# Moving steps between engine queues and giving weight blocks slots of their own in a two-layer graph attention kernel

## The chip, the cores and the metric

One core of a Trainium2 chip runs the whole kernel. The metric is the time of one execution on the device in microseconds (us). Five engines work side by side, each in the order of its own queue: TensorE (PE in the rows; its weight loads PEld), VectorE (DVE), ScalarE (ACT), GpSimd (POOL) and SyncE (SP), which only issues transfers (DMA). ScalarE issues transfers as well. Engines tell each other of finished work by semaphores.

## The reference

For 128 graphs of 64 nodes and 768 features, in two layers:

```python
h = jnp.maximum(_layernorm(x, axis=-1), 0.0)
for l in range(2):
    u_left = jnp.einsum('bih,bjh->bij', h, h @ W_left[l].T) / sqrt(768)      # u_right with W_right
    u = u_left * upper(adj, diagonal included) + u_right * lower(adj)
    e = jnp.exp(u) * adj
    attention = e / (jnp.sum(e, axis=2, keepdims=True) + 1e-10)
    ctx = jnp.matmul(attention, h @ W_lin[l].T + b_lin[l])
    h = relu((ctx - mean) / (std + 0.001) * ln_a[l] + ln_b[l])
return x + h
```

## The kernel before

**Groups.** 16 groups of 8 graphs (512 rows, four tiles of 128) in each of two layers make 32 iterations, G = 0 to 31. Each iteration has two phases. The *product phase* forms h @ W_lin of group G out of 14 products of half matrices (HP p m: p is the pair of tiles, m the product; nine matmuls each), in a scheme that needs sums and differences of blocks, and in its course finishes the scores of G. The *M phase* forms h @ W_left and h @ W_right of group G + 1 (M 0 to M 11, 18 matmuls each), the scores out of them (S 0 to S 5, the last one in the next product phase) and the attention products (C 0 to C 3). Every fp32 operand is held as two parts, high and low: ScalarE copies the high part, VectorE or GpSimd subtracts it for the low part. One matrix product is three passes over these parts.

**Order.** All engines walk one list of steps (h_phase_steps, L87; m_phase_steps, L71; iteration_steps, L110; regions, L136) and each takes what concerns it, so the list is the order of every queue. The steps that matter here, with the engines that have a part in them:

- HP (TensorE); HK, copies of a product out of PSUM (ScalarE, L989); HA, sums of products (VectorE, L1111); HH and HL, the split of a finished block (ScalarE L1001, VectorE L1048).
- UC and U: the scores' halves are copied across (ScalarE, L1009) and joined, masked and summed (VectorE, L1151 to L1160). EX is the exponential (ScalarE, L1013), EM its mask (VectorE, L1164), EP two transfers that move it (issued by ScalarE, L906), ET its split (ScalarE L1016, VectorE L1048).
- RL t loads tile t of a later group, transposed in 32-wide pieces by four transfers (SP, L479); TX t turns it (VectorE, L1060); T t and TL t split it (ScalarE L911, VectorE L1048). M 0 waits for the last TL, of tile 2.
- SA, SY, SX, SL: sums of tiles for the products (GpSimd L670 and L710, ScalarE L919).
- EL, YH, YL: in G = 1 to 6, two blocks of layer 1's W_left and W_right are loaded (SP, L582), split (ScalarE L952, GpSimd L692) and stored (SP, L588).
- V k: the same for layer 0's twelve blocks in the opening stage, beside the M phase of group 0 (SP L485 and L610, ScalarE L946, GpSimd L687).
- WL, WT, WB, WA, WC j: three blocks of rows of W_lin are loaded (SP L479, two times four transfers), turned (VectorE L1082), split, combined (GpSimd L670) and split again (ScalarE L940, VectorE L1048). That happens twice: in the opening stage (fi = 0) and in G = 15, the change of layers (fi = 1). The first HP behind either waits until all three are split. Before, block 0 is put into rows 0 and 1, blocks 1 and 2 both into rows 2 and 3 (w_rows, L436).
- CE t clears the attention product and takes its moments, F t normalizes and stores it (SP L624); from t = 2 on CE waits until the store of t - 2 has landed. HK 0 5 waits for all stores of the group before.
- R t writes tile t back into rows in the opening stage (VectorE, L1075), X and N normalize x.

In the rows the names of tiles tell the operation apart: pm, pu and pc are PSUM banks, ht the transposed h, hs its sums, wl W_lin, wr the blocks of W_left and W_right, gt their products, hl the finished blocks, et the exponential.

Of the kernel before, what the change touches and what calls it, by code (L numbers as in the profile page):

```python
# [109 lines left out]
def iteration_steps(turns, late, kind, early=False):  # L110
# [55 lines left out]
def gnn_kernel(nc, x, adj, w_left, w_right, w_lin, b_lin, ln_a, ln_b, h1, adj_t, out):  # L166
# [32 lines left out]
    with ExitStack() as ctx:  # L199
# [1083 lines left out]
```

## Time and profile before

| | us |
|---|---|
| three runs | 2815.37, 2820.42, 2820.96 |
| median | 2820.42 |
| profiled execution | 2805.46 |
| its span, first to last instruction | 2803.7 |
| TensorE busy (matmul) | 2661.4 |
| VectorE, ScalarE, GpSimd busy | 1837.5, 910.8, 707.9 |

The mean clock that TensorE was granted is 0.978 of full speed. Times in the rows count from the span's start. A line of a timeline gives the start, the time taken, the engine, the line, the operation, what it writes <- what it reads, how many instructions, and in brackets how long the engine was idle before it and who released it. An engine with a q behind it is its sequencer issuing a transfer.

### The profile page before, as it was taken

How to read it: one execution, taken by the hardware profiler on the slowest of the kernel's cores; microseconds unless marked ns; L12 is line 12 of the kernel's file. 1: busy time of each engine (PE TensorE's matmuls, PEld its weight loads, DVE VectorE, ACT ScalarE, POOL GpSimd, SP SyncE). 2: the span in 40 equal slices, each digit the busy share in tenths (PEclk: the TensorE clock that was granted, in tenths of full speed). 3: DMA queues.
4: the chain of work that ended last, by engine and by line, in shares of the span. 5: the costliest groups of instructions: out<-in, count | busy, mean ns of one | idle time of the engine just before them, and what ended most of it. 6: DMA issues, size and time to landing. Idle time of an engine off the chain costs nothing.

```text
span 2803.7 us, 41571 instructions
## 1 busy us (share of the span) xinstructions
PE 2661.4 (95%) x13324; PEld 2357.5 (84%) x13324; DVE 1837.5 (66%) x3606; ACT 910.8 (32%) x1511; POOL 707.9 (25%) x641
## 2 busy tenths in 40 slices
PE   7799999999999999999997999999999999999996
PEld 5688888888888888888886888888888888888886
DVE  4567676676666666666666666766666666666666
ACT  3333343333333333333333223333222333222332
POOL 5323331233211222202222222221122222012220
PEclk9899999999999999999998999999999999999998
DMA  8687767877678766687555765567776556777552
GB/s 239 160 227 220 203 195 219 226 220 199 164 187 215 212 172 175 166 218 217 150 150 143 203 186 159 170 153 177 200 202 174 157 171 149 185 205 202 149 166 83
DMA packets 618391, 516.43 MB, mean 184 GB/s; under 512 B 508000, under 2 KB 526432, under 8 KB 618336
## 3 DMA queue, kind: packets, MB, share of 16 engines
q10 hardware_dynamic: 70976, 296.77, 34.4%
q1 hardware_dynamic: 547360, 218.96, 33.4%
q8 instruction: 30, 0.49, 0.1%
q14 instruction: 25, 0.20, 0.0%
HBM read 416.55 MB, written 94.90 MB: 182 GB/s over the span
## 4 chain that ended last, share of the span: by engine, by line
PE 67%; DVE 11%; DMA 6%; SPq 5%; issue 4%; ACT 4%; POOL 1%; ACTq 1%; DVEq 0%
PE pm L749 45%; PE pu L850 8%; SPq L479 5%; PE pm L850 4%; DMA rows<-h_dram 4%; PE pu L820 4%; PE pc L872 3%; DVE side L1151 3%; DVE side L1224 1%; PE pu L872 1%; DVE side L1214 1%; POOL rows L670 1%; PE pc L850 1%; ACTq L906 1%; ACT side L989 1%
## 5 line engine op out<-in xcount | busy, mean ns | idle before, releaser
L749 PE MATMUL pm<-ht,wr 128*128 128x512 f32 (+1 forms) x6930 | 1622.2, 392 | 22.9 <-DVE gt L1048 17.3
L749 PEld LDWEIGHTS pm<-ht,wr 128*128 128x128 f32 x6930 | 1295.6, 189 | 285.9 <-DVE gt L1048 19.2
L1048 DVE TENSOR_TENSOR gt<-pm,gt 128x512 fp32r<-128x512 f32 x384 | 265.2, 691 | 517.9 <-ACT gt L958 516.3
L958 ACT CAST gt<-pm 128x512 fp32r<-128x512 f32 x384 | 224.4, 585 | 1068.4 <-PE pm L749 1068.1
L670 POOL TENSOR_TENSOR rows<-rows 128x384 f32<-128x384 f32 x280 | 321.1, 1171 | 979.9 <-DVE ht L1048 939.0
L850 PE MATMUL pm<-wl,hs 128*128 128x384 f32 x1152 | 240.0, 355 | 55.5 <-ACT side L989 55.5
L681 POOL TENSOR_TENSOR col<-col,powers 128x1 f32<-128x1 f32 x128 | 71.6, 568 | 831.5 <-DVE col L1205 779.0
L850 PEld LDWEIGHTS pm<-wl,hs 128*128 128x128 f32 x1152 | 212.1, 199 | 68.6 <-ACT side L989 68.6
L710 POOL TENSOR_TENSOR hs<-rows,hs 128x768 fp32r<-128x768 f32 x128 | 237.2, 1877 | 0.0
L850 PE MATMUL pu<-wl,hs 128*128 128x384 f32 x1152 | 218.4, 337 | 2.1 <-ACT side L989 2.0
L820 PEld LDWEIGHTS pu<-gt,ht 128*128 128x128 f32 x1536 | 210.9, 196 | 9.5
L820 PE MATMUL pu<-gt,ht 128*128 128x256 f32 x1536 | 214.5, 282 | 0.0
L850 PEld LDWEIGHTS pu<-wl,hs 128*128 128x128 f32 x1152 | 202.7, 189 | 4.1 <-ACT side L989 4.1
L1060 DVE STREAM_TRANSPOSE rows<-rows 128x768 f32<-128x768 f32 x124 | 117.0, 963 | 117.9 <-DMA rows<-h_dram 117.9
L1048 DVE TENSOR_TENSOR ht<-rows,ht 128x768 fp32r<-128x768 f32 x124 | 135.8, 1095 | 16.0 <-ACT ht L911 16.0
L850 PE MATMUL pc<-wl,ht 128*128 128x384 f32 x576 | 113.3, 341 | 29.9 <-DVE wl L1048 29.9
L1151 DVE TENSOR_TENSOR side<-pu,side 64x512 f32<-64x512 f32 x128 | 87.2, 681 | 77.4 <-ACT side L1009 75.4
L1224 DVE SCALAR_TENSOR_TENSOR side<-side,col,vec 128x768 f32<-128x768 f32 x126 | 129.0, 1024 | 4.4
L1214 DVE SCALAR_TENSOR_TENSOR side<-side,mom,vec 128x768 f32<-128x768 f32 x126 | 128.0, 1016 | 0.0
L850 PEld LDWEIGHTS pc<-wl,ht 128*128 128x128 f32 x576 | 101.6, 192 | 30.3 <-DVE wl L1048 30.3
L1197 DVE BATCH_NORM_STATS2 stats<-side 128x6 f32<-128x384 f32 x248 | 125.7, 549 | 0.0
L872 PE MATMUL pc<-hl,et 128*128 128x384 f32 x564 | 119.9, 339 | 3.6 <-DVE side L1183 3.6
(119 smaller groups left out, 2425.6 us busy)
## 6 DMA issues: line engine op xcount, KB each, us to landing
wr<-sides_split_dram ACTq DMA_DIRECT2D x372, 768.0 KB, 5.7
side<-in_x_dram SPq DMA_DIRECT2D x126, 384.0 KB, 5.8
h_dram<-side SPq DMA_DIRECT2D x124, 384.0 KB, 5.6
rows<-h_dram SPq DMA_DIRECT2D x496, 96.0 KB, 6.4
out_dram<-side SPq DMA_DIRECT2D x62, 384.0 KB, 5.3
sides_split_dram<-wr SPq DMA_DIRECT2D x12, 768.0 KB, 4.8
sides_split_dram<-gt SPq DMA_DIRECT2D x12, 768.0 KB, 3.4
rows<-in_L_gnn_W_lin_dram SPq DMA_DIRECT2D x48, 96.0 KB, 5.4
```

Source lines behind the costliest of these rows:

```text
L479: sp.dma_start(dst[32 * p:32 * p + 32, :].rearrange("b (c q a) -> b c q a", c=KC, q=Q), quads[p]).then_inc(loaded, 16)
L670: return nc.gpsimd.tensor_tensor(dst, a, b, op).then_inc(made, 1)
L710: nc.gpsimd.tensor_tensor(hs_pair(p, 2 - 2 * i, LO), by_graph(rows[:, 2 * p + 1 - i, :]), hs_pair(p, 2 - 2 * i, HI).bitcast(F32), ALU.subtract
L749: last = nc.tensor.matmul(pm[:, k % M_BANKS, t0 * P:t1 * P], wr[:, k % RING, a, kc, :], ht[:, kc, t0:t1, b, :], start=(kc == 0 and n == 0) ...
L820: last = nc.tensor.matmul(pu[:, t, b * 2 * P:(b + 1) * 2 * P], h_parts[:, b, :], gt[:, oc % 2, :, :, own], start=(oc == 0 and b == 0), sto ...
L850: last = nc.tensor.matmul(banks[p][bank_of[m]], operand(p, m, a, c), wl[:, b, W_TERM[m], c, :], start=(opens and n == 0), stop=(n == 3 * H ...
L872: last = nc.tensor.matmul(c_bank(part, t, half)[:, 0:own.stop - own.start], et[:, t, a, :], hl[:, H_SLOTS[t], b, own], start=(n == 0), sto ...
L958: nc.scalar.copy(gt_part(k, HI), by_node(pm[:, k % M_BANKS, :])).then_inc(m_hi, 1)
L1048: return nc.vector.tensor_tensor(dst, src, hi.bitcast(F32), ALU.subtract)
L1151: nc.vector.tensor_tensor(both, pu[near, pair, b * 2 * P:(b + 1) * 2 * P], both, ALU.add).then_inc(u_joined, 1)
L1214: nc.vector.scalar_tensor_tensor(out=row, in0=row, scalar=mom[:, t, 0:1], in1=vec[:, 1, :], op0=ALU.subtract, op1=ALU.mult).then_inc(f_cen ...
L1224: nc.vector.scalar_tensor_tensor(out=row, in0=row, scalar=col[:, SCALE, t:t + 1], in1=vec[:, 2, :], op0=ALU.mult, op1=ALU.add).then_inc(f_ ...
```

## The change

1. *Product phase, all iterations.* HK 0 6 stands ahead of U 1 and EX; HA c+b ahead of EM; EP and TL 0 come behind HK 1 4 and HH 0 12.
2. *G = 1 to 14.* Tile 2 is turned (TX 2) behind HL 0 21 instead of ahead of the first product; tile 3 stays where it was.
3. *G = 1 to 6.* YL, the low part of the early sides, is VectorE's instead of GpSimd's.
4. *Opening stage and G = 15.* Each weight block has slots of its own: in the opening, blocks 0 and 1 in rows and block 2 in two vector slots; in the change of layers, block 0 in two side slots and blocks 1 and 2 in rows. The loads are issued earlier, all steps of the blocks and those around them are placed anew, and F 3 of G = 15 comes at step 11 instead of 9.

```diff
 # h_phase_steps
-            *only(has_next, ("T", 0)), *only(early, ("YH", 0)), ("U", 1), ("EX",), ("HL", 0, 11), ("EM",),
-            ("HP", 1, 2), *only(early, ("YL", 0)), ("HP", 0, 6), ("HK", 0, 6), ("EP",), *only(has_next, ("TL", 0)),
-            ("HA", 0, "c+b"), ("HP", 1, 4), ("HK", 1, 4), ("HH", 0, 12), ("HL", 0, 12), *only(early, ("YH", 1), ("YL", 1)),
+            *only(has_next, ("T", 0)), *only(early, ("YH", 0)), ("HP", 1, 2), ("HP", 0, 6), ("HK", 0, 6), ("U", 1),
+            ("EX",), ("HL", 0, 11), ("HA", 0, "c+b"), ("EM",), *only(early, ("YL", 0)), ("HP", 1, 4), ("HK", 1, 4),
+            ("HH", 0, 12), ("EP",), *only(has_next, ("TL", 0)), ("HL", 0, 12), *only(early, ("YH", 1), ("YL", 1)),
 # iteration_steps, kind "change"
-        more = {1: [("RES",)], 2: [("WL", 0)], 3: [("WL", 1)], 4: [("WT", 0), ("WB", 0)], 5: [("WA", 0), ("WT", 1)],
-                6: [("WC", 0), ("RL", 0), ("RL", 1), ("WB", 1)], 7: [("WA", 1)], 8: [("WC", 1), ("WL", 2)],
-                10: [("WT", 2), ("WB", 2), ("WA", 2)], 11: [("WC", 2), ("RL", 2), ("RL", 3)]}
+        contexts = {0: [("C", 1), ("SY", 1), ("SX", 1), ("CE", 1), ("SL", 1)], 2: [("F", 0)], 3: [("C", 2), ("F", 1)],
+                    5: [("CE", 2)], 6: [("A",), ("C", 3)], 7: [("CE", 3)], 9: [("F", 2)], 11: [("F", 3)]}
+        more = {0: [("WL", 1), ("WL", 2)], 1: [("WT", 0), ("WB", 0)], 2: [("WA", 0)], 3: [("WC", 0)],
+                4: [("RES",), ("WT", 1), ("WB", 1)], 5: [("WA", 1)], 6: [("WC", 1), ("RL", 0), ("RL", 1)],
+                8: [("WT", 2), ("WB", 2)], 9: [("WA", 2)], 10: [("WC", 2), ("RL", 2), ("RL", 3)]}
...
+    ahead = [("WL", 0)] if kind == "change" else []
+    return h_phase_steps(turns, late, True, norm, early) + ahead + [("CE", 0)] + m_phase_steps(extra)
 # regions: the opening stage
-    first = [("X", 0, 1), ("X", 1, 1), ("N", 0, 1), ("N", 1, 1), ("P", 0), sides[0], ("X", 2, 1), ("P", 1), ("N", 2, 1),
+    first = [("WL", 0), ("WL", 1), ("X", 0, 1), ("X", 1, 1), ("N", 0, 1), ("N", 1, 1), ("P", 0), sides[0], ("X", 2, 1), ("P", 1), ("N", 2, 1),
              ("X", 3, 1), ("N", 3, 1)]
-    second = [("P", 2), ("P", 3), sides[1], sides[2]]
-    extra = {0: [("R", t) for t in T_ORDER], 1: [("X", 0, 2), ("A",), ("SA", 0), ("SA", 1)],
-             2: [("N", 0, 2), ("X", 1, 2), ("SY", 0), ("SX", 0), ("SL", 0), ("WL", 0)],
-             3: [("N", 1, 2), ("SY", 1), ("SX", 1), ("SL", 1), ("WL", 1), ("XL", 2, 2)],
-             4: [("XL", 3, 2), ("WT", 0), ("WB", 0)], 5: [("X", 2, 2), ("WA", 0), ("WT", 1)],
-             6: [("N", 2, 2), ("WC", 0), ("RL", 0), ("RL", 1), ("WB", 1)], 7: [("WA", 1)],
-             8: [("X", 3, 2), ("WC", 1), ("WL", 2)], 9: [("N", 3, 2)], 10: [("WT", 2), ("WB", 2), ("WA", 2)],
-             11: [("WC", 2), ("RL", 2), ("RL", 3)]}
+    second = [("P", 2), ("P", 3), ("WL", 2), sides[1], sides[2]]
+    extra = {0: [("WT", 0), ("WB", 0)], 1: [("X", 0, 2), ("A",), ("WA", 0)], 2: [("N", 0, 2), ("X", 1, 2), ("WC", 0)],
+             3: [("N", 1, 2), ("WT", 1), ("WB", 1), ("XL", 2, 2)], 4: [("R", 0), ("R", 1), ("WA", 1), ("XL", 3, 2)],
+             5: [("WC", 1), ("X", 2, 2), ("SA", 0)], 6: [("R", 2), ("R", 3), ("SY", 0), ("SX", 0), ("N", 2, 2)],
+             7: [("X", 3, 2), ("SL", 0), ("WT", 2), ("WB", 2), ("SA", 1)],
+             8: [("N", 3, 2), ("RL", 0), ("RL", 1), ("WA", 2), ("SY", 1), ("SX", 1)], 9: [("SL", 1)],
+             10: [("WC", 2), ("RL", 2), ("RL", 3), ("VL",)]}
...
     for k in range(9):
         extra[k] = [sides[k + 3]] + extra[k]
...
-            (*EARLY, True, iteration_steps((2,), (3,), "norm", True)),
-            (EARLY[1], half - 2, True, iteration_steps((2,), (3,), "norm")),
-            (half - 2, half - 1, False, iteration_steps((2,), (3,), "plain")),
+            (*EARLY, True, iteration_steps((), (2, 3), "norm", True)),
+            (EARLY[1], half - 2, True, iteration_steps((), (2, 3), "norm")),
+            (half - 2, half - 1, False, iteration_steps((), (2, 3), "plain")),
...
+        def w_pair(fi, j):
+
+            if j == (0 if fi else 2):
+                slots = side[:, 2:4, :] if fi else vec[:, 1:3, :]
+            else:
+                at = 2 * (j - fi)
+                slots = rows[:, at:at + 2, :]
+            return slots[:, 0, :], slots[:, 1, :]
 # SyncE, WL
-                        if j == 2:
-                            sp.wait_ge(w_split, SPLITS_W * fi + 8)
-                        else:
-                            sp.wait_ge(s_split, 4 * N + 2 * j + 2)
+                        if fi == 0 and j == 2:
+                            sp.wait_ge(c_full, 2 * TILES)
+                        elif fi and j == 0:
+                            for i in range(2):
+                                sp.wait_ge(n_stored[i], norm_count(PER - 1, 2 + i))
+                        elif fi:
+                            sp.wait_ge(s_split, 4 * N + 2 * j)
 # GpSimd: YL is taken out; VectorE has it:
+                    elif kind == "YL":
+                        m = step[1]
+                        dve.wait_ge(y_hi, 2 * (G - 1) + m + 1)
+                        low_part(gt_spare(m, LO), side[:, 2 + m, :], gt_spare(m, HI)).then_inc(y_split, 1)
```

## Rows read from the trace of the kernel before

**Rows 1.** The page, transfers: line, KB each, us from issue to landing.
```profile
h_dram<-side SPq DMA_DIRECT2D x124, 384.0 KB, 5.6
```

**Rows 2.** Waits of TensorE: line waited for, us in total, times, longest.
```profile
PE pm L850 <- ACT side L989: 55.5, 41, 4.7
PE pc L850 <- DVE wl L1048: 29.9, 2, 15.0
```

**Rows 3.** TensorE by stage: stretch, busy (count), clock; sums over 6, 8, 14 phases.
```profile
0.00:110.15 110.15, 71.40 (x333) 0.88 0.84 236
1408.61:1517.58 108.97, 86.35 (x416) 0.92 0.61 159
1765.22:1847.24 82.02, 81.59 (x416) 1.00 0.68 180
...
sum 183.28, PE 158.19; mean PE 26.36
...
sum 231.34, PE 207.64; mean PE 25.95
...
1765.22:1790.12 24.90, 24.47 (x143) 1.00 0.23 69
...
sum 353.17, PE 343.10; mean PE 24.51
```

**Rows 4.** Timeline of a product phase in layer 1, G = 19.
```profile
1773.99 1.72 PE L850 MATMUL pm<-wl,hs 128*128 128x384 f32 x9
1775.55 1.73 PE L850 MATMUL pu<-wl,ht 128*128 128x384 f32 x9
1777.08 0.46 ACT L989 COPY side<-pm 128x384 f32<-128x384 f32 x1
1777.59 1.85 PE L850 MATMUL pm<-wl,hs 128*128 128x384 f32 x9 [0.32 <-ACT side L989]
1777.67 1.30 ACTq L906 DMA_DIRECT2D ebd<-us  x2
1779.28 1.73 PE L850 MATMUL pu<-wl,hs 128*128 128x384 f32 x9
1781.12 1.86 PE L850 MATMUL pm<-wl,ht 128*128 128x384 f32 x9
```

**Rows 5.** Timeline of a product phase in layer 0, G = 10.
```profile
987.19 0.98 DVE L1060 STREAM_TRANSPOSE rows<-rows 128x768 f32<-128x768 f32 x1 [6.77 <-DMA rows<-h_dram]
990.41 0.29 DVE L1160 TENSOR_TENSOR us<-side 128x128 f32<-128x128 f32 x1
991.27 3.12 PE L850 MATMUL pm<-wl,hs 128*128 128x384 f32 x9 [2.47 <-ACT side L989]
```

**Rows 6.** Timeline of a product phase with early sides, G = 6.
```profile
639.96 1.73 PE L850 MATMUL pc<-wl,ht 128*128 128x384 f32 x9
640.93 0.42 SPq L582 DMA_DIRECT2D side<-in_L_gnn_W_left_dram  x1
646.60 1.81 POOL L692 TENSOR_TENSOR gt<-side,gt 128x768 fp32r<-128x768 f32 x1 [26.83 <-ACT gt L952]
646.75 1.81 DVE L1160 TENSOR_TENSOR us<-side 128x128 f32<-128x128 f32 x1
```

**Rows 7.** Landing of transfers, over all: line 582 (sides), then tile ebd.
```profile
DMA to landing us min/median/max: 3.5/4.2/4.8
...
DMA to landing us min/median/max: 2.1/2.3/5.4
```

**Rows 8.** Timeline of the opening stage.
```profile
34.56 4.27 PE L749 MATMUL pm<-ht,wr 128*128 128x512 f32 x18
44.81 5.62 SPq L479 DMA_DIRECT2D rows<-in_L_gnn_W_lin_dram  x8
67.85 4.11 POOL L670 TENSOR_TENSOR rows<-rows 128x384 f32<-128x384 f32 x4
```

**Rows 9.** Timeline of the change of layers, G = 15.
```profile
1453.29 10.44 SPq L479 DMA_DIRECT2D rows<-in_L_gnn_W_lin_dram  x8
```

More of the change, by code:

```diff
@@ L128, in iteration_steps @@
     elif kind == "change":
-        more = {1: [("RES",)], 2: [("WL", 0)], 3: [("WL", 1)], 4: [("WT", 0), ("WB", 0)], 5: [("WA", 0), ("WT", 1)],
-                6: [("WC", 0), ("RL", 0), ("RL", 1), ("WB", 1)], 7: [("WA", 1)], 8: [("WC", 1), ("WL", 2)],
-                10: [("WT", 2), ("WB", 2), ("WA", 2)], 11: [("WC", 2), ("RL", 2), ("RL", 3)]}
+        contexts = {0: [("C", 1), ("SY", 1), ("SX", 1), ("CE", 1), ("SL", 1)], 2: [("F", 0)], 3: [("C", 2), ("F", 1)],
[3 more added lines that the diff above has]
+                8: [("WT", 2), ("WB", 2)], 9: [("WA", 2)], 10: [("WC", 2), ("RL", 2), ("RL", 3)]}
     extra = {k: contexts.get(k, []) + more.get(k, []) for k in range(K_SIDES)}
-    return h_phase_steps(turns, late, True, norm, early) + [("CE", 0)] + m_phase_steps(extra)
+    ahead = [("WL", 0)] if kind == "change" else []
+    return h_phase_steps(turns, late, True, norm, early) + ahead + [("CE", 0)] + m_phase_steps(extra)
 def regions(groups):
     sides = [("V", k) for k in range(K_SIDES)]
-    first = [("X", 0, 1), ("X", 1, 1), ("N", 0, 1), ("N", 1, 1), ("P", 0), sides[0], ("X", 2, 1), ("P", 1), ("N", 2, 1),
+    first = [("WL", 0), ("WL", 1), ("X", 0, 1), ("X", 1, 1), ("N", 0, 1), ("N", 1, 1), ("P", 0), sides[0], ("X", 2, 1), ("P", 1), ("N", 2, 1),
              ("X", 3, 1), ("N", 3, 1)]
-    second = [("P", 2), ("P", 3), sides[1], sides[2]]
-    extra = {0: [("R", t) for t in T_ORDER], 1: [("X", 0, 2), ("A",), ("SA", 0), ("SA", 1)],
[6 rows of a table removed]
+    second = [("P", 2), ("P", 3), ("WL", 2), sides[1], sides[2]]
+    extra = {0: [("WT", 0), ("WB", 0)], 1: [("X", 0, 2), ("A",), ("WA", 0)], 2: [("N", 0, 2), ("X", 1, 2), ("WC", 0)],
[5 rows of a table added]
+    for k in (9, 10, 11):
+        extra.setdefault(k, [])
     for k in range(9):
@@ L272, in gnn_kernel @@
         ring_loaded = [sem(f"ring_loaded{i}") for i in range(RING)]
-        w_loaded = [sem(f"w_loaded{i}") for i in range(2)]
+        w_loaded = [sem(f"w_loaded{i}") for i in range(3)]
         w_turned = sem("w_turned")
@@ L555, in walk @@
                         X = G + 2
-                        if fresh:
-                            sp.wait_ge(w_split, SPLITS_W * fi + (12 if t >= 2 else 4))
+                        if first == PER - 1:
+                            sp.wait_ge(w_split, SPLITS_W + (12 if t >= 2 else 8))
                         else:
@@ L616, in walk @@
                             load_vector(0, 0)
-                    if first < 0 and kind == "M" and step[1] in (4, 6):
-                        sp.wait_ge(c_full, 2 * TILES)
-                        load_vector(0, step[1] // 2 - 1)
+                    if kind == "VL":
+                        sp.wait_ge(w_split, SPLITS_W)
+                        for i in range(1, 3):
+                            load_vector(0, i)
                     if kind == "F":
@@ L688, in walk @@
                                                 slot[:, HI].bitcast(F32), ALU.subtract).then_inc(v_split, 1)
-                    if kind == "YL":
-                        m = step[1]
-                        pool.wait_ge(y_hi, 2 * (G - 1) + m + 1)
-                        nc.gpsimd.tensor_tensor(gt_spare(m, LO), side[:, 2 + m, :], gt_spare(m, HI).bitcast(F32),
-                                                ALU.subtract).then_inc(y_split, 1)
                     if kind == "SA":
@@ L698, in walk @@
                         y1, y2 = rows[:, 2 * p + 1, 0:HALF], rows[:, 2 * p + 1, HALF:H]
-                        pool.wait_ge(ht_split, 4 * N + 3 + p)
+                        pool.wait_ge(ht_split, 4 * N + (2 * p + 2 if first < 0 else p + 3))
                         combine(y2, y1, y2, ALU.add, s_made)
@@ L715, in walk @@
                         j = step[1]
-                        r = w_rows(j)
-                        x1, x2 = rows[:, r, 0:HALF], rows[:, r, HALF:H]
-                        y1, y2 = rows[:, r + 1, 0:HALF], rows[:, r + 1, HALF:H]
+                        top, low = w_pair(fi, j)
+                        x1, x2, y1, y2 = top[:, 0:HALF], top[:, HALF:H], low[:, 0:HALF], low[:, HALF:H]
                         made = SPLITS_W * fi + 4 * j
@@ L923, in walk @@
                         at = slice(j * P, (j + 1) * P)
-                        r = w_rows(j)
+                        pair = w_pair(fi, j)
                         if kind == "WB":
@@ L930, in walk @@
                                 dst = wl[:, HI, 0:2, :, at] if i == 0 else wl[:, HI, 2, :, at]
-                                src = rows[:, r, :] if i == 0 else rows[:, r + 1, HALF:H]
+                                src = pair[0] if i == 0 else pair[1][:, HALF:H]
                             else:
@@ L934, in walk @@
                                 dst = wl[:, HI, 3 + 2 * i:5 + 2 * i, :, at]
-                                src = rows[:, r + i, :]
+                                src = pair[i]
                             if kind == "WB" and i == 1:
@@ L1078, in walk @@
                         j = step[1]
-                        dve.wait_ge(w_loaded[1 if j else 0], w_loads(fi, j))
+                        dve.wait_ge(w_loaded[j], 16 * TURNS * 2 * (fi + 1))
                         for i in range(2):
-                            stage = rows[:, w_rows(j) + i, :]
+                            stage = w_pair(fi, j)[i]
                             nc.vector.transpose(stage, stage).then_inc(w_turned, 1)
@@ L1085, in walk @@
                         at = slice(j * P, (j + 1) * P)
-                        r = w_rows(j)
+                        pair = w_pair(fi, j)
                         for i in range(2):
@@ L1090, in walk @@
                                 own = (2, slice(None), at)
-                                src = rows[:, r + 1, HALF:H].rearrange("p (c n) -> p c n", c=HC)
+                                src = pair[1][:, HALF:H].rearrange("p (c n) -> p c n", c=HC)
                             else:
                                 own = (slice(0, 2) if kind == "WB" else slice(3 + 2 * i, 5 + 2 * i), slice(None), at)
-                                src = rows[:, r + i, :].rearrange("p (i c n) -> p i c n", i=2, c=HC)
+                                src = pair[i].rearrange("p (i c n) -> p i c n", i=2, c=HC)
                             low_part(wl[:, LO, *own], src, wl[:, HI, *own]).then_inc(w_split, 1)
```

8 lines of the change are left out of this document (2 added, 6 removed).

## The prediction

> **What bounds the kernel now.** I read the waits of TensorE first: in the whole trace its only large idle groups are 55.5 us behind ScalarE's copies of line 989 (41 times) and 29.9 us behind VectorE's weight splits (2 times, the longest 15.0) [rows 2]. Then a table by stage, because TensorE is nearly full only in some of them: a layer-1 iteration has 81.59 us of matmul in 82.02, the opening stage 71.40 in 110.15 and the change of layers 86.35 in 108.97 [rows 3]. The rest is in the product phase (from the first HP to the first M of the next group): fourteen layer-1 iterations take 353.17 us, 25.2 each (two are longer, the usual one takes 24.90); the eight of G = 7 to 14 take 231.34, 28.9 each; the six with early sides (G = 1 to 6) 183.28, 30.5 each [rows 3]. TensorE runs the same 14 products, one S and one C in all of them, so the differences are waits, and what is lost there is on the path: the M phase behind it has no slack. Last I read the timelines around these waits.
>
> **Layer 1, what only the reorder does.** Without a wait products follow each other by 1.56 us (1773.99 to 1775.55). HP 0 7 is due at 1777.11 and starts at 1777.59; HP 0 4 is due 1.56 behind 1779.28 and starts at 1781.12; with the slower fill behind each (1779.28 is 1.69 behind, not 1.56) some 0.9 to 1.0 us are lost [rows 4]. HP 0 7 waits for HK 0 6 (1777.08, 0.46), which stands behind the exponential on ScalarE although its product ended near 1775.7; moved ahead, it is done near 1776.2, 0.9 before it is needed. HA c+b then no longer waits behind EM and TL 0, so HK 1 4, HH 0 12, HL 0 12 and HA t+b come about 0.6 earlier and HP 0 4 runs on. **Price:** EP now stands behind HK 1 4 and HH 0 12, issuing near 1778.2 instead of 1777.67 [rows 4]; the second copy is issued some 0.65 later and its landing takes 2.1 to 5.4, median 2.3 [rows 7]. ET, HK 1 5, T 3, HH 0 21, T 1 and HK 1 1 are queued on ScalarE behind that landing, and HP 1 6 waits for HK 1 1: with the landing as in before I find it 0.2 us late. So -0.75 an iteration, bounds -1.0 (all of the loss) and +0.2 (the landing 1 us later): 14 x -0.75 = **-10.5** (-14 to +3).
>
> **G = 7 to 14, the third tile.** VectorE sits idle 6.77 us until tile 2 has landed, transposes it (0.98) and only then joins the scores; HK 0 1 waits for that and HP 0 6 comes 2.47 us late and then runs at half speed, 3.12 instead of 1.56 [rows 5]. In layer 1, where nothing is turned in front of U, HP 0 6 has no wait [rows 4]. So the phase falls to the usual layer-1 length with the reorder, 24.90 - 0.75 = 24.15, plus what the transpose costs in its new place. There it lies behind HL 0 21, where VectorE would otherwise wait for HK 1 1: hidden, I take 0.15; exposed it is 0.97. The tile has then been there for some 10 us. 24.3 (24.0 to 25.2): 8 x (24.3 - 28.9) = **-37** (-39 to -30). The clock is part of that: the wait is gone, and with it the half speed that follows it in the rows.
>
> **G = 1 to 6, the split of early sides.** The same, and three things more. YL leaves POOL for VectorE: two operations over a whole tile, each about as long as a turn, 0.98 [rows 5]. Against that, a POOL subtraction of 1.81 starts at 646.60 and VectorE's small add beside it takes 1.81 [rows 6] instead of 0.29 [rows 5]: 1.5 us given back. The Trainium skill, "SBUF — State Buffer", section "SBUF: two separate sides", says that the engine that starts second waits until the first releases a port pair shared by the two; the rows agree, and by it alone the move of YL is about even. Second, HK 0 6 now stands behind YH 0 on ScalarE, and YH 0 waits for the load of its side. That load is issued at 640.93 [rows 6] and lands 3.5 to 4.8 later, median 4.2 [rows 7], so at 645.1 at worst by the median, 644.6 at best; YH 0 and HK 0 6 need some 1.3 more, while HP 0 7 is due at 639.96 + 3 x 1.56 = 644.64: 1.4 us late. Third, HA t+b stands behind YL 1, which waits for YH 1, which is behind EP on ScalarE: HP 0 4 another 1.3 late. 24.3 + 2.7 = 27.0, 0.3 for the fill behind two waits: 27.3. Bounds 26.3 (half of the waits) and 29.2 (both waits, and the half clock of rows 5 behind them): 6 x (27.3 - 30.5) = **-19.5** (-25 to -8).
>
> **The opening stage.** W 0 and W 1 now lead SP's queue, behind the prologue's loads: 16 pieces at 0.70 (8 in 5.62) [rows 8], 11.2 us in all. Behind them wait V 0's store and the load of side 3, which go out that much later, near 24; then W 2's 8 pieces stand in front of the stores of V 1 and V 2 and the loads of sides 4 and 5. On ScalarE V 3 stands ahead of WB 0, so VectorE waits in WB 0, too. By this order M 4 can start at 46 rather than 34.56 [rows 8]: 11 lost. From there 8 M of 4.1 (4.27 with the drain of the last matmul) and 5 S of about 1 end at 84. POOL becomes next: three weight blocks of 4.11, two SA of the same four operations [rows 8] and a V each, a subtraction of YL's size (1.81, rows 6), alternate in one queue, V 11 behind SL 0 and SA 1, W A 2 behind V 11; I find M 11 waiting for V 11, WC 2 ending near 95, and the first HP at 96, not 110.15. The last wait of 15.0 [rows 2] goes mostly into earlier ones. **-14**; bounds -25 (POOL packed without gaps) and 0 (each wait that goes is found again in front).
>
> **The change of layers.** W 0 goes to side slots that are free before CE 0, W 1 and W 2 into rows as soon as SL 0 and SL 1 have left them, some 20 us earlier than today. The final wait of 14.9 goes, as W 2 is split during M 11. What stays: F 0's store is now queued behind 16 pieces of W on SP, 10.4 us for eight beside the ring loads [rows 9], and CE 2 waits for that store; followed through the queues that leaves C 3 some 3.6 late, about what TensorE already loses there today. The stage: 108.97 to 88 = -21. But F 3 moves from step 9 to 11, and its store stands behind the 8 pieces of RL 2 and RL 3; it lands 5.6 after its issue [rows 1], about 6 us after HK 0 5 of the next group wants its slot. HK 0 5, UC 0 and the whole score chain are behind it: +5.5 in G = 16. Together **-15.5** (-24 to -4).
>
> G = 0, 16 and 31 gain the reorder as well: **-2** (-4 to 0).
>
> **The sum**: -10.5 - 37 - 19.5 - 14 - 15.5 - 2 = -98.5, with ends -131 and -39. The profiled execution took 2805.46 (its span 2803.7), so it becomes 2707. The runs shown have a median of 2820.42, 15 higher, and I predict for them: **2722**.
>
> **Rivals.** (1) *VectorE's order takes the wait's place.* With TX 2, TX 3, two YL and every TL in one queue, M 0 is held by TL 2: phases of 25.2, 29.0 and 24.9 give -30 - 9 - 4, with the stages -30 and 2 less: -73, 2747. For it: POOL's SA runs beside TL 2, and two inputs of VectorE slow down beside POOL [rows 6]. Against: G = 16 and layer 1 start M 0 without a wait. (2) *SP's queue eats the weight stages.* The opening stays at 110 and the store of F 3 costs 20 in G = 16: -69, 2751. For it: a queue in order, with 24 slow pieces in front. (3) *Slower: the exponential's copies land late.* EP goes out at the same time as the adjacency's loads, in the change just before W 0. If the landing takes 5.4 instead of 2.3 in every iteration [rows 7], HK 1 1 is 2.9 late, HP 1 6 waits for it and runs at half clock (1.56 more, rows 5): 32 x 4.5 = +144 - 98 = +46, 2866. It decides once the stall with its clock passes 98/32 = 3.1 us in each, a landing of 3.9. Against: the median is 2.3 [rows 7], with the same loads beside it. "DMA: Bandwidth & Descriptors" of the Trainium skill, section "Issuing engines are not separate DMA queues", is the rule that speaks for it: transfers issued by ScalarE and by SP run on the same engines and interleave. (4) *The turn is still waited for* in its new place, so G = 1 to 14 gain the reorder alone: -98 + 45 = 2767. Against: tile 3 is loaded behind tile 2, and its turn shows no wait.
>
> **Chances.** Forecast 0.60 (2690 to 2740 by itself), rival 1 0.16, rival 2 0.15, rival 3 0.04, rival 4 0.03, something near no change 0.02. The range 2690 to 2776 holds the first, second, third and fifth. A measurement of this kernel tells about 0.2% from no change. Faster 0.94, same 0.02, slower 0.04.
>
> **What would show it.** The wait on line 1060 for rows gone in G = 1 to 14; product phases near 24.2, 24.3 and 27.3; no POOL line 692; the long waits of pc on weight splits gone, M 4 of the opening near 46 and the first HP near 96; HK 0 5 of G = 16 waiting for a store. It is wrong if M 0 waits for line 1048, if ET waits for ebd in most iterations, or if the opening ends past 105.

## The result and the profile after

The changed kernel takes **2728.14 us** (median of 4 runs, 2721.32 to 2732.33) against 2820.69 for the kernel before (4 runs, 2815.37 to 2822.9): ratio **0.9672, 95% interval 0.9647 to 0.9697**. Its profiled execution took 2721.32 (span 2719.1, granted clock 0.988) against 2805.46 (span 2803.7, 0.978), so the span is 84.6 shorter. The forecast was 2722 for the median, and -98.5 for the profiled execution, which came out at -84.1.

The table sets the terms of the sum against the stages of the two traces (us):

| stage | before | after | forecast | measured |
|---|---|---|---|---|
| opening, to the first HP | 110.15 | 103.95 | -14 | -6.2 |
| product phase, G = 0 | 26.90 | 31.43 | in the -2 | +4.5 |
| six phases, G = 1 to 6 | 183.28 | 163.63 | -19.5 | -19.7 |
| eight phases, G = 7 to 14 | 231.34 | 190.96 | -37 | -40.4 |
| stage G = 15, change of layers | 108.97 | 85.89 | -21 | -23.1 |
| product phase, G = 16 | 26.31 | 33.06 | +5.5 | +6.8 |
| fourteen phases of layer 1 | 353.17 | 346.69 | -10.5 | -6.5 |

The thirty M phases between them did not change: 1714.6 before and 1715.3 after, all together; the last product phase, G = 31, is 0.9 shorter. First the windows of TensorE in the changed kernel, which answer to [rows 3]: stretch, busy (count), clock, DMA share, GB/s; the sums belong to the six, the eight and the fourteen phases.

```profile
0.00:103.95 103.95, 73.64 (x333) 0.88 0.77 227
103.95:135.38 31.43, 28.22 (x140) 0.86 0.71 141
1346.92:1432.81 85.89, 82.43 (x416) 1.00 0.68 169
1432.81:1465.87 33.06, 26.87 (x141) 0.90 0.49 123
...
sum 163.63, PE 148.01; mean PE 24.67
...
sum 190.96, PE 190.96; mean PE 23.87
...
1774.87:1798.79 23.92, 23.92 (x142) 1.00 0.21 68
...
sum 346.69, PE 339.97; mean PE 24.28
```

In G = 7 to 14 busy time and length are equal: TensorE waits nowhere. The next view is the waits (line waited for, us in total, times, longest), which answers to [rows 2].

```profile
PE pm L854 <- ACT side L993: 22.9, 13, 6.2
...
PE pc L854 <- DVE wl L1052: 4.3, 2, 3.6
...
ACT et L1020 <- DMA ebd<-us: 25.3, 27, 2.8
```

The copies of line 993 (989 before) now hold TensorE for 22.9 us instead of 55.5, the weight splits for 4.3 instead of 29.9. The timeline of G = 10 answers to [rows 5]. The first HP starts at 941.92. HP 0 6 starts 8.77 behind it with no wait and at full speed, and tile 2 is turned 10 us behind HP 0 6, after HL 0 21, where VectorE did not have to wait for it.

```profile
950.69 1.72 PE L854 MATMUL pm<-wl,hs 128*128 128x384 f32 x9
...
960.94 0.97 DVE L1064 STREAM_TRANSPOSE rows<-rows 128x768 f32<-128x768 f32 x1
```

The timeline of G = 6 answers to [rows 6]. Both waits that the forecast put there are there: HP 0 7 stands 1.71 behind HK 0 6, which stands behind YH 0 and the load of its side (1.4 forecast); HP 0 4 stands 1.24 behind HA t+b (line 1119, done just before it), which stands behind YL 1 (1.3 forecast). G = 6 has the longest first wait of the six, which take 0.68 to 1.71; the second is 1.23 to 1.26 in all but G = 1 (2.20).

```profile
626.91 0.83 ACT L956 CAST gt<-side 128x768 fp32r<-128x768 f32 x1 [2.26 <-DMA side<-in_L_gnn_W_left_dram]
627.65 0.47 ACT L993 COPY side<-pm 128x384 f32<-128x384 f32 x1
628.17 1.83 PE L854 MATMUL pm<-wl,hs 128*128 128x384 f32 x9 [1.71 <-ACT side L993]
...
631.33 0.96 DVE L1052 TENSOR_TENSOR gt<-side,gt 128x768 fp32r<-128x768 f32 x1
...
632.80 1.85 PE L854 MATMUL pm<-wl,ht 128*128 128x384 f32 x9 [1.24 <-DVE side L1119]
```

The timeline of the opening shows where 8 of the forecast 14 us stayed. M 4 starts at 46.98 (46 forecast), but from there the M don't run back to back.

```profile
51.51 1.56 ACT L944 CAST wl<-rows 128x768 fp32r<-128x768 f32 x2 [2.04 <-POOL rows L680]
52.98 0.58 ACT L962 CAST gt<-pm 128x512 fp32r<-128x512 f32 x1
55.58 7.06 PE L753 MATMUL pm<-ht,wr 128*128 128x512 f32 x18 [4.24 <-DVE gt L1052]
...
76.51 0.90 ACT L923 CAST hs<-rows 128x768 fp32r<-128x768 f32 x1 [6.10 <-POOL rows L680]
...
80.26 0.57 ACT L962 CAST gt<-pm 128x512 fp32r<-128x512 f32 x1
81.61 5.99 PE L753 MATMUL pm<-ht,wr 128*128 128x512 f32 x18 [4.09 <-DVE gt L1052]
...
98.68 4.40 POOL L715 TENSOR_TENSOR hs<-rows,hs 128x768 fp32r<-128x768 f32 x2
99.62 4.27 DVE L1052 TENSOR_TENSOR wl<-vec,wl 128x768 fp32r<-128x768 f32 x2 [4.10 <-ACT wl L944]
103.95 3.25 PE L854 MATMUL pc<-wl,ht 128*128 128x384 f32 x9 [3.63 <-DVE wl L1052]
```

ScalarE's copy of pm (line 962) stands behind casts of sums that GpSimd has not made yet (line 680: WA 0, then SA 0); the next M but one (M 5, M 9) waits for that copy and then runs slower (7.06 and 5.99 instead of 4.3). Of the wait of M 5 some 1.3 is VectorE's, which splits WC 0 before it splits the copy. At the end WC 2's two splits take 4.27 on VectorE beside SL 1 on GpSimd.

Then G = 0 and G = 16, SP's queue and those that wait for it. The pieces of RL 0 to RL 3, 16 in all, go out from 96.11 and take 21.70; the first 8 are tiles 0 and 1, which G = 0 needs at once, and VectorE waits 7.27 for the first of them. In the kernel before (first line) the same 8 were out long before the first HP at 110.15. In G = 16 the ReLU of F 3 ends on ScalarE at 1436.49, but its store goes out only at 1440.95, 4.5 later, because the 8 pieces of RL 2 and RL 3 hold SP for 8.13; HK 0 5 waits 7.93 for the store.

```profile
75.47 6.09 SPq L479 DMA_DIRECT2D rows<-h_dram  x8
```

```profile
96.11 21.70 SPq L484 DMA_DIRECT2D rows<-h_dram  x16
...
111.76 0.98 DVE L1064 STREAM_TRANSPOSE rows<-rows 128x768 f32<-128x768 f32 x1 [7.27 <-DMA rows<-h_dram]
...
118.57 2.58 PE L854 MATMUL pm<-wl,hs 128*128 128x384 f32 x9 [3.21 <-ACT side L993]
...
1432.78 8.13 SPq L484 DMA_DIRECT2D rows<-h_dram  x8
1435.64 0.85 ACT L1037 ACTIVATE side<-side 128x768 f32<-128x768 f32 x1 [3.52 <-DVE side L1232]
1440.95 0.65 SPq L634 DMA_DIRECT2D h_dram<-side  x1
...
1444.42 0.48 ACT L993 COPY side<-pm 128x384 f32<-128x384 f32 x1 [7.93 <-DMA h_dram<-side]
```

### The profile page after: what moved, and what is told of

It reads as the page before. It is cut to its first block, busy times and chain, and to the rows that moved or that the text cites. A ratio compares the mean times of both kernels' runs of the same rounds, so it can differ in the third digit from the quotient of the medians.

```text
span 2719.1 us, 41585 instructions
## 1 busy us (share of the span) xinstructions
PE 2632.0 (97%) x13324; PEld 2339.3 (86%) x13324; DVE 1838.0 (68%) x3618; ACT 915.2 (34%) x1511; POOL 692.0 (25%) x629
## 4 chain that ended last, share of the span: by engine, by line
PE 84%; SPq 5%; DVE 3%; DMA 3%; POOL 2%; ACT 2%; issue 1%; ACTq 0%; DVEq 0%
PE pm L753 51%; PE pu L854 10%; PE pm L854 9%; PE pu L824 6%; SPq L484 4%; PE pc L876 3%; PE pc L854 3%; POOL rows L680 1%; PE pu L876 1%; DMA out_dram<-side 1%; DMA h_dram<-side 1%; DMA side<-in_L_gnn_W_left_dram 1%; DVE side L1232 0%; ACT side L993 0%; DVE side L1222 0%
## 5 line engine op out<-in xcount | busy, mean ns | idle before, releaser
L753 PE MATMUL pm<-ht,wr 128*128 128x512 f32 (+1 forms) x6930 | 1621.7, 391 | 23.9 <-DVE gt L1052 18.8
L854 PE MATMUL pm<-wl,hs 128*128 128x384 f32 x1152 | 225.4, 339 | 22.9 <-ACT side L993 22.9
L854 PEld LDWEIGHTS pm<-wl,hs 128*128 128x128 f32 x1152 | 204.0, 190 | 27.1 <-ACT side L993 27.1
L923 ACT CAST hs<-rows 128x768 fp32r<-128x768 f32 x128 | 115.6, 903 | 41.5 <-POOL rows L680 39.7
L854 PE MATMUL pm<-wl,ht 128*128 128x384 f32 x576 | 112.7, 339 | 8.4 <-DVE side L1119 8.4
```

Of the source, the lines that this page charges most:

```text
L753: last = nc.tensor.matmul(pm[:, k % M_BANKS, t0 * P:t1 * P], wr[:, k % RING, a, kc, :], ht[:, kc, t0:t1, b, :], start=(kc == 0 and n == 0) ...
L854: last = nc.tensor.matmul(banks[p][bank_of[m]], operand(p, m, a, c), wl[:, b, W_TERM[m], c, :], start=(opens and n == 0), stop=(n == 3 * H ...
```

## The experiments

Where only one execution of a kernel was taken, the total is told but little rests on it: the stages are read from the traces. One stage sets the limit of every total. The product phases of layer 1 mostly take 23.9 to 24.2 with the new order and 24.9 with the old, but two to seven in each trace are longer, because HK 0 5 waits there for a store to the output. The kernel before and only_turn have the same code in layer 1:

```profile
ACT side L989 <- DMA out_dram<-side: 11.7, 2, 7.2
```

is the wait in the kernel before, and in only_turn it is

```profile
ACT side L989 <- DMA out_dram<-side: 46.8, 8, 7.2
```

so that the fourteen phases take 353.2 there and 366.5 here. With the new order they took 346.7 to 356.2 in the eleven traces that have it. A total of one execution can therefore differ by some 10 us from this alone, and by more in all: the kernel before took between 2804.33 and 2826.76 in the runs taken beside the experiments.

The traces show a part of the reason, again in SP's queue. A group's last store stands there behind the 16 pieces of RL 0 to RL 3. In the changed kernel these take 25.44 in G = 19 and 31.63 in G = 17, and the store goes out 5.3 before the first HP of the next group or only 1.3 before it:

```profile
1574.09 31.63 SPq L484 DMA_DIRECT2D rows<-h_dram  x16
...
1741.38 25.44 SPq L484 DMA_DIRECT2D rows<-h_dram  x16
```

Over the thirteen traces the pieces take 28.2 (median) ahead of the 57 phases of layer 1 in which HK 0 5 waits for a store, and 24.0 ahead of the 125 others. Why the pieces take longer at times stays open.

**Only the reorder** of the product phase, on the kernel before (lines shortened; YL 0 is there in G = 1 to 6 alone):

```diff
-  ("U", 1), ("EX",), ("HL", 0, 11), ("EM",), ("HP", 1, 2), YL 0, ("HP", 0, 6), ("HK", 0, 6), ("EP",), ("TL", 0), ("HA", 0, "c+b"), ...
+  ("HP", 1, 2), ("HP", 0, 6), ("HK", 0, 6), ("U", 1), ("EX",), ("HL", 0, 11), ("HA", 0, "c+b"), ("EM",), YL 0, ..., ("EP",), ("TL", 0), ...
```

> The kernel before with the new order of the product phase alone (HK 0 6 ahead of EX, HA c+b ahead of EM, EP and TL 0 behind HH 0 12); tile 2 is still turned in front, YL is GpSimd's, the weights are as before. Theory (parts add up, each has its own wait): layer-1 product phases (G = 17 to 30) near 24.1 each as in the changed kernel; G = 7 to 14 keep the wait in front of HP 0 6 and its half clock and fall by the reorder's 0.75 at most, to 28.2; G = 1 to 6 lose the second wait of some 2 us, to about 29. In all -20, near 2800 for a time like the 2820 of before. Rival (the reorder is what frees layer 0): G = 7 to 14 fall below 26.

Measured: 2799.92 beside 2818.11. Layer 1 did what was forecast: the usual phase 24.08 instead of 24.89, all fourteen 350.2. G = 1 to 6 gave 3.1 together (30.0 each, 29 forecast), and G = 7 to 14 gave nothing (+1.1; 29.1 each, 28.2 forecast). So the total met its forecast of -20 by luck: by the traces the span is only 5.5 below that of the kernel before (2798.2, 2803.7). Their windows and the row of G = 9 say why: the copy of HK 0 1 still stands behind the score sums, which stand behind the turn, and HP 0 6 comes 2.63 late and slower.

```profile
901.03 2.79 PE L850 MATMUL pm<-wl,hs 128*128 128x384 f32 x9 [2.63 <-ACT side L989]
...
sum 232.48, PE 208.05; mean PE 26.01
```

**Only the turn** of tile 2 moved, on the kernel before:

```diff
-  (*EARLY, True, iteration_steps((2,), (3,), "norm", True)),
+  (*EARLY, True, iteration_steps((), (2, 3), "norm", True)),
...
```

> The kernel before with tile 2 turned behind HL 0 21 in G = 1 to 14 and nothing else. Theory: the wait in front of HP 0 6 goes, G = 7 to 14 fall from 28.9 to the 24.9 of layer 1 in before plus 0 to 0.2, G = 1 to 6 to about 26 to 27; layer 1 stays at 24.9. In all -50 to -55. Rival (the turn is only worth something together with the reorder, VectorE being too late in its new order): G = 7 to 14 stay above 27.

Measured: 2780.71 beside 2818.11. The eight phases fell to 24.88 each, the old length of layer 1 [rows 3], as the forecast's step has it: -32.3. The six with early sides gave only 5.9 (29.6 each, 26 to 27 forecast), and so the two together 38 instead of 50 to 55. In G = 6 the place of the wait for the turn is taken by two others: by HK 0 6 behind YH 0, and by HA t+b at the end of a chain that starts with EM, whose mask takes 1.84 beside YL 0 on GpSimd, and goes on through EP and HK 1 4 in ScalarE's queue. Behind the second wait TensorE runs at half speed:

```profile
641.09 1.83 PE L850 MATMUL pm<-wl,hs 128*128 128x384 f32 x9 [1.09 <-ACT side L989]
...
646.60 3.23 PE L850 MATMUL pm<-wl,ht 128*128 128x384 f32 x9 [2.12 <-DVE side L1111]
...
sum 199.04, PE 195.61; mean PE 24.45
```

The two parts are not a sum. In G = 7 to 14 the turn alone gives 32.3, the reorder alone nothing, both 40.4: the reorder's 1.0 in each appears only once the longer wait in front of it is gone. This is why the reorder had to be forecast on top of the moved turn.

**The old weight stages**: opening and change of layers as before, the rest as changed (the old step tables, slots and waits of the weight blocks put back).

> The changed kernel with the weight blocks, the opening stage and the change of layers as before. Theory by the traces: the opening is 110 again and G = 0's product phase 26, together 1 us more than the changed kernel's 103.95 + 31.43; the stage of G = 15 is about 108.5 and G = 16's phase 25.5, together 15 more than 85.89 + 33.06. So the weights' part of the change is worth about 16 us: 16 longer than the changed kernel. Rival (the opening gains more than its own stage shows, as later groups wait for what it leaves behind): 25 or more longer, with a longer G = 1.

Measured: 2737.58, 16.3 above the profiled execution of the changed kernel; the four stages are 15.3 of it, close to the 16 expected. By stage: opening 110.16 (103.95), G = 0 25.72 (31.43), stage G = 15 107.72 (85.89), G = 16 26.03 (33.06). The gain of 6.2 in the opening is given back in G = 0 (+5.7) almost whole, and of 21.8 in the change of layers 7.0 go to G = 16; what the new weight order brings comes from the change of layers.

**YL back on GpSimd**, otherwise as changed:

```diff
+  if kind == "YL":
+      m = step[1]
+      pool.wait_ge(y_hi, 2 * (G - 1) + m + 1)
+      nc.gpsimd.tensor_tensor(gt_spare(m, LO), side[:, 2 + m, :], gt_spare(m, HI).bitcast(F32), ALU.subtract).then_inc(y_split, 1)
```

> The changed kernel with YL given back to GpSimd. Theory: even, the six product phases of G = 1 to 6 together 163.6 plus or minus 3, because VectorE is spared two operations but is held by GpSimd's two of 1.8 beside it. Rival (VectorE's queue is what the phases wait for, so sparing it shortens them): 6 or more less. Rival (GpSimd's longer operation and the held VectorE come on top): 6 or more longer, with HP 0 4 later by 1 us or more each.

Measured: 2732.87. The six phases take 170.5 instead of 163.6 (the seven kernels that have the changed code there take 160.3 to 164.6), so the split on VectorE is worth 1 to 1.7 in each. That is the size of the second rival, but not its sign: HP 0 4 comes earlier and not later, in G = 6 at 17.04 behind the first HP instead of 18.40, with a wait of 0.23 instead of 1.24, and two waits for ScalarE's copies follow it (0.47 and 0.98). Over the six phases TensorE is idle 16.6 instead of 15.6 and busy 153.9 instead of 148.0, so most of the loss is in longer busy time: the granted clock is 0.89 in one of the six and 0.94 in two, in the changed kernel 0.94 in one. On VectorE two instructions beside GpSimd's take over three times as long, 1.31 for the mask instead of 0.41 in G = 6 of the changed kernel, and 1.90 for a split of 0.56:

```profile
632.35 1.84 POOL L702 TENSOR_TENSOR gt<-side,gt 128x768 fp32r<-128x768 f32 x1 [26.08 <-ACT gt L961]
633.16 1.31 DVE L1173 TENSOR_TENSOR us<-us,mask 128x256 f32<-128x256 f32 x1
...
637.75 1.90 DVE L1057 TENSOR_TENSOR hl<-side,hl 128x384 fp32r<-128x384 f32 x1 [1.49 <-ACT hl L1010]
```

**YH 0 behind HK 0 6**, to take the first wait of the early sides away:

```diff
-  YH 0, ("HP", 1, 2), ("HP", 0, 6), ("HK", 0, 6), ("U", 1),
+  ("HP", 1, 2), ("HP", 0, 6), ("HK", 0, 6), YH 0, ("U", 1),
```

> The changed kernel with YH 0 behind HK 0 6 on ScalarE, so that the copy doesn't wait for the side's load. Theory: the first wait of G = 1 to 6 (0.7 to 1.7 us in front of HP 0 7) goes, and the second, of HP 0 4 behind YL 1, stays at 1.2 to 2: the six phases fall from 163.6 to 153 to 158. Rival (the second wait grows by what the first loses, HA t+b being bound by the load of the second side through YH 1 and YL 1): 160 to 164.

Measured: 2719.47, the six phases 160.2, which can't be told from the lowest of the seven kernels without the edit (160.3); the rival's range holds. The first wait is gone, and the second is longer: HP 0 4 in G = 6 waits 1.52 for HA t+b, in the six phases 1.5 to 3.3, instead of 1.24. A part of the wait moved: TensorE is idle 12.2 in the six phases, 13.0 to 16.5 in the seven kernels.

```profile
626.52 1.83 PE L854 MATMUL pm<-wl,ht 128*128 128x384 f32 x9 [1.52 <-DVE side L1119]
```

**YH 1 and YL 1 later too**, behind HL 0 22:

```diff
-  ("HL", 0, 12), YH 1, YL 1, adj, XL 0, XL 1, ("HP", 0, 7), ("HA", 0, "t+b"), ("HH", 0, 22), ("HL", 0, 22),
+  ("HL", 0, 12), ("HP", 0, 7), ("HA", 0, "t+b"), ("HH", 0, 22), ("HL", 0, 22), YH 1, YL 1, adj, XL 0, XL 1,
```

> G = 1 to 6: YH 0 behind HK 0 6 (as in yh_behind), and YH 1 and YL 1, with the adjacency's and the rows' loads, behind HL 0 22. Theory, order in the queues: both waits (HK 0 6 behind YH 0; HA t+b behind YL 1) go, and the six phases take 145 to 150 together, 24.2 to 25 each, instead of 163.6; time 13 to 18 below the changed kernel. Rival, VectorE is full: the two splits only push the turns and TL behind them, M 0 or HP 1 1 waits, and the six take 154 to 160.

Measured: 2733.71; the six phases 161.8 (25.87 to 28.84), again among the 160.3 to 164.6 without the edit. Neither range holds. The rival is right that the waits come back later in the order, but neither M 0 nor HP 1 1 waits: the order frees HA t+b from YL 1 only to let it wait for YL 0 (544.69) and what follows it (0.79), and a new wait of 0.65 appears in front of HP 1 6 behind the turn and the split of ET, where HK 1 1's copy stands behind T 1. Three of the six come down to 25.9, still 2.0 above G = 7 to 14: 1.44 is these two waits and 0.58 more busy time of TensorE (24.45 instead of 23.87). In the other three HA t+b costs 1.85 to 2.83.

```profile
547.49 1.86 PE L854 MATMUL pm<-wl,ht 128*128 128x384 f32 x9 [0.79 <-DVE side L1119]
...
553.12 1.84 PE L854 MATMUL pu<-wl,hs 128*128 128x384 f32 x9 [0.65 <-ACT side L993]
```

**F 3 one step earlier**, in step 10 ahead of WC 2 (the line of `contexts` for the change of layers: `10: [("F", 3)]` instead of 11):

> The changed kernel with F 3 of G = 15 at step 10, in front of WC 2, RL 2 and RL 3 on every queue, instead of step 11. Theory (HK 0 5 of G = 16 waits for F 3's store, which stands behind RL 2 and RL 3 on SP): the wait of 6.19 in G = 16 goes, its product phase falls from 33.06 to 25 to 27; the stage of G = 15 grows by at most 2.3, since WC 2 comes that much later on VectorE. Net -4 to -8. Rival (G = 16 waits for tiles 0 and 1, loaded late, as G = 0 does): the phase stays above 31.

Measured: 2720.14. G = 16 falls from 33.06 to 26.77, so its wait was F 3's store; but the stage before it grows from 85.89 to 90.33, 4.4 where at most 2.3 were expected, so that 1.9 is left of the 4 to 8. F 3's ReLU now stands on ScalarE ahead of WC 2's casts and waits for VectorE's chain, and the first HP waits 4.54 for the weights:

```profile
1429.68 0.84 ACT L1037 ACTIVATE side<-side 128x768 f32<-128x768 f32 x1 [3.00 <-DVE side L1232]
...
1433.16 3.25 PE L854 MATMUL pc<-wl,ht 128*128 128x384 f32 x9 [4.54 <-DVE wl L1052]
```

**F 3 behind WC 2, ahead of RL 2 and RL 3:**

```diff
-  9: [("F", 2)], 11: [("F", 3)]} ... 10: [("WC", 2), ("RL", 2), ("RL", 3)]}
+  9: [("F", 2)]} ... 10: [("WC", 2), ("F", 3), ("RL", 2), ("RL", 3)]}
```

> In the change of layers F 3 goes behind WC 2 in step 10 and ahead of RL 2 and RL 3, so its store no longer stands behind their 16 pieces. Theory, SP's queue: the store is issued about 1436 instead of 1440.95 (3.5 to 4.5 us earlier), the phase of G = 16 falls from 33.06 to 29 to 30.5, and the stage of G = 15 stays at 85.5 to 86.5; net -2.5 to -4. Rival, the landing: the store lands beside the 16 pieces of RL 2 and RL 3 now and takes that much longer, so G = 16 stays above 32.

Measured: 2717.42; G = 16 30.16, stage G = 15 85.70. The pieces of RL 2 and RL 3, 8 and not 16, are a part of the wait: the store goes out as soon as F 3 ends on ScalarE, at 1436.2, and HK 0 5 waits 5.29 for it instead of 7.93. The rest is F 3 itself, and the landing, which took longer this time (median 5.2 for the stores of F 2 and F 3, 4.0 in the changed kernel).

```profile
1441.95 0.48 ACT L993 COPY side<-pm 128x384 f32<-128x384 f32 x1 [5.29 <-DMA h_dram<-side]
```

**V 11 ahead of SA 1** on GpSimd, in the opening:

```diff
-  7: [("X", 3, 2), ("SL", 0), ("WT", 2), ("WB", 2), ("SA", 1)], 8: [..., ("RL", 1), ("WA", 2), ...
+  7: [("X", 3, 2), ("SL", 0), ("WT", 2), ("WB", 2)], 8: [..., ("RL", 1), ("SA", 1), ("WA", 2), ...
```

> The changed kernel with SA 1 of the opening stage behind V 11 in GpSimd's queue instead of ahead of it. Theory (G = 0 waits 3.21 for tile 1, whose load RL 1 stands on SP behind V 11's store, and V 11 stands behind SA 1 on GpSimd): V 11's store goes out some 4 us sooner, RL 0 and RL 1 with it; the wait of G = 0 in front of HP 0 6 and its half clock go, its phase falls from 31.43 to 26 to 28; the opening stays within 2 of 103.95. Net -3 to -6. Rival (the loads themselves are slow, 21.7 us for 16 pieces): the phase stays above 30.

Measured: 2716.72; the opening 103.82, G = 0 26.00 instead of 31.43. V 11's store leaves SP at 90.52 instead of 94.63 and the ring pieces (those of RL) behind it from 92.40 instead of 96.11, and HP 0 6 waits 1.64 behind the turn instead of 3.21.

```profile
92.40 21.75 SPq L484 DMA_DIRECT2D rows<-h_dram  x16
...
114.51 1.85 PE L854 MATMUL pm<-wl,hs 128*128 128x384 f32 x9 [1.64 <-ACT side L993]
```

That wait is 1.6 of the 5.4 gained. The other 3.9 is busy time, 24.35 instead of 28.22: the phase runs at a granted clock of 1.00 instead of 0.86, behind a last wait of the opening of 0.21 instead of 3.63. The wait of the opening now stands in front of M 11 (2.85 instead of 1.04), which runs slower in its place, so the opening as a whole is no shorter.

**Pairs one M later, SA 0 ahead of X 2, SL 1 behind WC 2**, on top of v11_first:

```diff
-  5: [("WC", 1), ("X", 2, 2), ("SA", 0)], 6: [..., ("SY", 0), ("SX", 0), ("N", 2, 2)], 7: [("X", 3, 2), ("SL", 0), ...], 8: [..., ("SY", 1), ("SX", 1)], 9: [("SL", 1)],
+  5: [("WC", 1), ("SA", 0), ("X", 2, 2)], 6: [..., ("N", 2, 2)], 7: [("X", 3, 2), ("SY", 0), ("SX", 0), ("SL", 0), ...], 8: [...], 9: [("SY", 1), ("SX", 1), ("SL", 1)],
+  if first < 0 and p == 1:
+      pool.wait_ge(w_split, SPLITS_W)   (ahead of SL 1)
```

> On top of v11_first (opening 103.82 us): the copies SY/SX of both pairs go one M later, SA 0 ahead of X 2, and SL 1 on GpSimd waits for the end of WC 2. Theory, ScalarE's queue: the wait of 4.1 us before M 9 and the 2.9 us before M 11 come from pm copies that stand behind casts of line 923, which wait for GpSimd's sums; they go, GpSimd starts SL 0 some 3 us earlier, and WC 2's splits take about 2 us together instead of 4.28. First HP at 97 to 99, time 2710 to 2713. Rival, GpSimd as the bound: the queue of GpSimd from 81 on (about 4.1 for each of SL 0, SA 1, WA 2) sets the end whatever ScalarE does, so only the 2 us of WC 2 go: first HP at 101 to 102.

Measured: 2714.73; the opening 99.17, at the edge of the 97 to 99 expected and below the rival's 101 to 102. The copy of pm no longer stands behind the casts of SX 0 (77.93 instead of 80.26), M 9 starts at 79.28, and WC 2's splits take 1.83 without SL 1 beside them.

```profile
77.93 0.57 ACT L964 CAST gt<-pm 128x512 fp32r<-128x512 f32 x1
...
79.28 4.38 PE L755 MATMUL pm<-ht,wr 128*128 128x512 f32 x18 [1.75 <-DVE gt L1054]
...
97.29 1.83 DVE L1054 TENSOR_TENSOR wl<-vec,wl 128x768 fp32r<-128x768 f32 x2 [2.71 <-ACT wl L946]
```

M 5 still waits 4.27 and takes 5.96, as the casts of WC 0 were not moved. Of the 4.65 gained, 3.2 go in G = 0 (29.16): the ring pieces don't come that much earlier, so HP 0 6 waits 3.31 for the turn again.

**Joined**: the orders of pool_order (with v11_first) and f3_ahead in one kernel.

> The orders of v11_first, pool_order and f3_ahead in one kernel. If the gains stand in stages of their own, they add: opening and G = 0 together 128.3 us (135.4 in the changed kernel), G = 16 at 30.2 (33.1), the rest as in the changed kernel, so 9 to 10 below it: profiled about 2711, median 2717 to 2720, ratio to the kernel before 0.963 to 0.965. Rival: the longer phases in layer 1 (waits for stores to the output), which come and go from run to run by some 10 us, hide it: ratio 0.967, as the changed kernel.

Measured over 5 runs: 2720.48 median (2716.9 to 2727.72) beside 2816.16, ratio 0.9658 with the interval 0.9634 to 0.9683. That can't be told from the changed kernel's 0.9672. The stages hold their gains (opening and G = 0 together 127.5 instead of 135.4; G = 16 30.3 instead of 33.1), and in the profiled execution layer 1, 355.6 instead of 346.7, took as much back. Both ratios forecast lie in the interval, so these runs don't decide between them.

## Why the prediction came out

**Right by its own steps.** The third tile: the phases of G = 7 to 14 are 23.87, not 24.3; the transpose behind HL 0 21 is hidden whole, and the fill that I left in layer 1's 24.15 is gone, too. G = 1 to 6: both named waits are there, near their sizes (1.4 and 1.3 forecast; 0.68 to 1.71 and mostly 1.23 to 1.26). That the sum was met within 0.2 is luck: the seven kernels with the same code there give -18.7 to -23.0.

The price of YL on GpSimd was mis-sized: yl_pool shows that some 6 to 10 of the 19.7 us come from its move, which I called about even. The rule of the Trainium skill, "SBUF — State Buffer", section "SBUF: two separate sides", is that a VectorE operation with two SBUF inputs and a GpSimd operation hold a port pair in turn, the one that starts second waiting for the whole of the other. The times agree (1.31 instead of 0.41 beside GpSimd). But counting the held instructions gives only 0.9 + 1.3 against two splits of 0.95, which is about even indeed. Of the 6.9 that yl_pool is longer, 5.9 are longer busy time of TensorE; how the move leads to it is not shown.

The change of layers: -23.1 and +6.8 against -21 and +5.5. The store of F 3 is the cause of the latter, as f3_step10 shows; its place behind RL 2 and RL 3 is 2.9 of it (f3_ahead), and F 3's own later step and the landing are taken to be the rest. The reorder in layer 1: the usual phase -0.85 against -0.75; the fourteen gave 6.5 instead of 10.5 for the three longer phases, which only_turn shows to come and go without a change.

**The step that failed: the opening, -14 for -6.2.** "From there 8 M of 4.1 and 5 S of about 1 end at 84" took TensorE as running free behind M 4. I had GpSimd's queue as a bound for the end only; it also holds ScalarE, whose pm copies stand behind casts of GpSimd's sums, and through it M 5 and M 9 (4.24 and 4.09, and 4.4 more by the slower M behind them: 7.06 and 5.99 against 4.3). pool_order moves the second group of these casts, SA 0 and SL 1, and the opening ends at 99.17, 3.2 from the 96 forecast, with the wait of M 5 still in it; which of its three moves brings how much was not separated.

**The term that had the wrong sign: G = 0, inside -2, +4.5.** I costed the three weight blocks on SP and not what the new order does to RL 0 and RL 1, whose 8 pieces left SP from 75.47 before and now stand behind V 11's store and fall into the phase. Of the +4.5, 2.7 is idle time of TensorE (3.2 instead of 0.5) and 1.8 is slower matmuls (28.2 busy instead of 26.4). v11_first shows the queue's part, the wait of HP 0 6 halved; the rest of its gain, to 26.00, is the clock behind the opening's last wait. The queue is the mechanism of rival 2, SP's queue, in a place that I didn't price.

**The rivals.** M 0 isn't held by TL 2 in any of G = 7 to 14. Rival 2 came in part: 8 of the opening's 14 us stayed, and the store of F 3 cost 2.9 behind SP's queue, not 20. The slower case, ebd landing late, has no sign: the landing's median is 2.2. But ET does wait for ebd in 27 of 32 iterations, 25.3 us in all (in 2 iterations and 2.7 us before), which I had named as a sign of being wrong. EP goes out later now, ScalarE stands there a little, and TensorE doesn't wait for it in any of G = 7 to 14. The sign was badly chosen; that TensorE waits behind HK 1 1 would have been the right one. The turn is not waited for in its new place.

The half speed was read a little too dear: the 3.12 of [rows 5] is to be set against 1.72, the length of the same row without a wait, not against the 1.56 from one product to the next.

The total came within 0.3%, and that is partly luck. The stages were forecast at -98.5 and gave -84.1 in the profiled execution. The misses in the opening (7.8), G = 0 (some 5), layer 1 (4.0) and G = 16 (1.3) were partly met by G = 7 to 14 (3.4 better) and the change of layers (2.1), and 8 of the 14 by the place of the profiled execution under the median: 6.8 here, where I had taken over the 15 of the kernel before.

## What to carry to other kernels

The gains of two edits in one chain need not add up (32.3 and nothing alone, 40.4 together): forecast the smaller one only on top of the edit that removes the longer, and look at what is due next in the same queue before counting it at all. When transfers are moved forward in a queue, cost the last transfer behind them as well, down to the engine that needs it. In a stage of alternating engines, a copy that frees TensorE's bank should not be queued behind work that waits for the slowest engine.

## What the runs showed of the hardware

VectorE's subtraction beside GpSimd depends on where its inputs lie. WC 2's splits read two tiles of SBUF (wl, vec) and take 4.27 beside SL 1 and 1.83 without it. The split of gt, which reads pm, takes 0.68 at 88.83 in the middle of GpSimd's four sums of SA 1, as it does anywhere else: 96 of these splits in the changed kernel's trace start during an instruction of GpSimd of over 0.8 us, and none took more than 0.70.

```profile
88.45 4.36 POOL L680 TENSOR_TENSOR rows<-rows 128x384 f32<-128x384 f32 x4
88.83 0.68 DVE L1052 TENSOR_TENSOR gt<-pm,gt 128x512 fp32r<-128x512 f32 x1
```

Ring pieces of 96 KB have no fixed price on SP: 8 took 8.13 at 1432.78, 16 took 21.70 at 96.11 and 31.63 at 1574.09, or 1.0, 1.36 and 1.98 each, against 0.70 for weight pieces in the opening of the kernel before [rows 8]. A store behind them in the same queue goes out that much later.
